# A recommendation model's forward pass: one tile's table lines fetched one by one, the left-over branch moved between engines, and another order for the last field

## The edit

All four direct fields of tile 14 come as single lines: 512 instead of 384. SyncE issues 304 (96 of them before the check for left-over terms, the rest behind it), ScalarE 112 at the start in lots of 28 and 96 more between its copies, four to a unit, with a unit for each load of 24 byte numbers. Byte numbers are read from places that are multiples of 16 bytes. GpSimd's list of gathers is one shorter. The check for left-over terms moves from VectorE to SyncE, and GpSimd would add them; TensorE adds the (zero) left-over tiles of every half when the half opens. The windows of W1 come with one DMA instead of 17. The last field is transposed without its squares' sum, which a matmul of its own adds to the last logit, and two filler matmuls ahead of the last tile's transposes are gone.

```diff
     SINGLE_TILE = TILES - 2
-    SINGLES = [(SINGLE_TILE, i) for i in range(3)]
+    SINGLES = [(SINGLE_TILE, i) for i in range(DIRECT)]
     assert (1 + F * V) * ROW < 1 << 24
-    BATCH = 32
-    BY_ACT = 32
+    BY_SP, SP_AHEAD, ACT_FIRST = 304, 96, 112
+    BATCH, ACT_BATCH = 32, 28
+    PER_UNIT, UNIT_BATCH = 4, 24
+    BETWEEN = len(SINGLES) * P - BY_SP - ACT_FIRST
+    BATCH_UNITS = 1 + UNIT_BATCH // PER_UNIT
+    assert ACT_FIRST % ACT_BATCH == 0 and BETWEEN % UNIT_BATCH == 0
+    assert all(n % 4 == 0 for n in (BY_SP, SP_AHEAD, BATCH, ACT_BATCH, UNIT_BATCH))
...
-    LEFT_AT = 11
-    LATE = 4
+    FINISH_FROM = 12
     FINAL = []
     for h in range(NH - 1):
-        FINAL += [max([CLOSES[h]] + [k + 2 for k in FINAL[-1:]] + [LEFT_AT + 1])]
+        FINAL += [max([CLOSES[h]] + [k + 2 for k in FINAL[-1:]] + [FINISH_FROM])]
...
+    BETWEEN_FROM = 2
+    BETWEEN_TO = BETWEEN_FROM + BATCH_UNITS * (BETWEEN // UNIT_BATCH)
...
+        last_logit = xt[N % 2][:, 0:1]
+
+        def logits(t, n):
+            return last_logit if t == TILES - 1 else logit_ps[:, t:t + n]
...
-        def fetch_singles(engine, start, stop):
-            numbers = [engine.alloc_register(f"number{b}") for b in range(BATCH)]
-            for j, (t, i) in enumerate(SINGLES):
+        def load_bytes(engine, numbers, first):
+            for j in range(first // P, (first + len(numbers) - 1) // P + 1):
                 engine.wait_ge(single_made[j], 16)
-                for first in range(start, stop, BATCH):
-                    engine.load(numbers, single_at[:, j * P + first:j * P + first + BATCH])
-                    for b in range(BATCH):
-                        byte = bass.RuntimeValue.of_register_unchecked(numbers[b], min_val=0, max_val=4 * F * V * ROW)
-                        engine.dma_start(direct[first + b:first + b + 1, t, i, :].bitcast(U8),
-                                         row_bytes[:, bass.ds(byte, 4 * ROW)]).then_inc(single_landed[j], 16)
+            engine.load(numbers, single_at[:, first:first + len(numbers)])
+
+        def fetch_single(engine, number, r):
+            j, p = divmod(r, P)
+            t, i = SINGLES[j]
+            byte = bass.RuntimeValue.of_register_unchecked(number, min_val=0, max_val=4 * F * V * ROW)
+            engine.dma_start(direct[p:p + 1, t, i, :].bitcast(U8), row_bytes[:, bass.ds(byte, 4 * ROW)]
+                             ).then_inc(single_landed[j], 16)
+
+        def fetch_singles(engine, start, stop, numbers):
+            for first in range(start, stop, len(numbers)):
+                n = min(len(numbers), stop - first)
+                load_bytes(engine, numbers[:n], first)
+                for b in range(n):
+                    fetch_single(engine, numbers[b], first + b)
...
-            sp.dma_start(w1_field[E:ROW + 1, D1:WIDE], ident[0:TERMS, 0:TERMS]).then_inc(w1_field_loaded, 16)
-            fetch_singles(sp, 0, P - BY_ACT)
+            sp.dma_start(w1_field[E:ROW, D1:WIDE - 1], ident[0:E + 1, 0:E + 1]).then_inc(w1_field_loaded, 16)
+            numbers = [sp.alloc_register(f"number{b}") for b in range(BATCH)]
+            fetch_singles(sp, 0, SP_AHEAD, numbers)
+
+            sp.wait_ge(left_zeroed, 1)
+            sp.wait_ge(left_known, 1)
+            left = sp.value_load(left_i[0:1, 0:1], min_val=0, max_val=B * S)
+            with sp.If(left > 0):
+                sp.wait_ge(left_filled, 1)
+            sp.sem_inc(left_ready, 1)
+            fetch_singles(sp, SP_AHEAD, BY_SP, numbers)
...
+            def add_left():
+                left_step(nc.gpsimd.tensor_scalar(left_place[:], places[:], 1 / P, (P - 1) / (2 * P), ALU.mult, ALU.add))
+                left_settle()
+                gp.wait_ge(left_tables_made, 2)
+                left_step(nc.gpsimd.tensor_scalar(left_col[:], left_place[:], ROUND, ROUND, ALU.add, ALU.subtract))
...
                                channel_multiplier=0, allow_small_or_imprecise_dtypes=True).then_inc(left_tables_made, 1)
-                gp.wait_ge(left_rows_made, 1)
-                for f in range(S):
-                    if f:
-                        gp.wait_ge(left_added, f)
-                    gp.dma_start(left_w1[:], W1[f * E:(f + 1) * E, :].unsqueeze(0).broadcast_to([P, E, D1])
-                                 ).then_inc(left_w1_loaded, 16)
-                    for t in range(TILES):
-                        fetch(left_in[:, t, :], left_row[:, t // HT, f, t % HT:t % HT + 1], left_landed)
+                add_left()
+            gp.sem_inc(left_filled, 1)
...
             def square_field():
                 dve.wait_ge(last_field_landed, 16)
-                step(nc.vector.tensor_tensor(last_field_squares[:], last_field[:, FM], last_field[:, FM], ALU.mult))
+                step(nc.vector.scalar_tensor_tensor(out=last_field_squares[:], in0=last_field[:, FM],
+                                                    scalar=square_scale[:, 0:1], in1=last_field[:, FM],
+                                                    op0=ALU.mult, op1=ALU.mult))
                 settle()
-                nc.vector.tensor_reduce(last_field[:, ROW:ROW + 1], last_field_squares[:], AX.X, ALU.add
+                nc.vector.tensor_reduce(last_field_square[:], last_field_squares[:], AX.X, ALU.add
                                         ).then_inc(last_field_squared, 1)
...
-                if k == LEFT_AT:
-                    dve.wait_ge(left_zeroed, 1)
-                    left = dve.value_load(left_i[0:1, 0:1], min_val=0, max_val=B * S)
-                    with dve.If(left > 0):
-                        add_left()
-                    dve.sem_inc(left_ready, 1)
...
                 elif kind == "field":
-                    pe.wait_ge(last_field_squared, 1)
-                    last = nc.tensor.matmul(xt[k % 2][0:ROW + 1, 0:P], lhsT=last_field[:], rhs=ident[:],
+                    pe.wait_ge(last_field_landed, 16)
+                    last = nc.tensor.matmul(xt[k % 2][0:ROW, 0:P], lhsT=last_field[:], rhs=ident[:],
                                             start=True, stop=True)
...
+            def add_left(h):
                 pe.wait_ge(left_ready, 1)
                 for t in range(HT * h, HT * (h + 1)):
-                    closing = stop and t == HT * (h + 1) - 1
                     last = nc.tensor.matmul(sums(h, all_rows, t, 1), lhsT=left_wide[:, t, :], rhs=ident[:],
-                                            start=False, stop=closing)
+                                            start=False, stop=False)
                 return last
...
-                        if opening and h >= LATE:
-                            last = add_left(h, False)
-                if k in FINAL[:LATE]:
-                    last = add_left(FINAL.index(k), True)
+                                                stop=h < NH - 1 and k == CLOSES[h] and h not in halves_of[k][j + 1:])
+                        if opening:
+                            last = add_left(h)
                 last.then_inc(first_done, 1)
...
-                    last = nc.tensor.matmul(logit_ps[:, i:i + 1], lhsT=ends[:, i * P:(i + 1) * P], rhs=out_weights[:],
-                                            start=True, stop=True)
+                    last = nc.tensor.matmul(logits(i, 1), lhsT=ends[:, i * P:(i + 1) * P], rhs=out_weights[:],
+                                            start=i < TILES - 1, stop=True)
                 last.then_inc(logit_done, 1)
 
-            def stay_busy(n):
+            def add_square():
+                pe.wait_ge(x_kept, N - 1)
+                pe.wait_ge(last_field_squared, 1)
+                nc.tensor.matmul(last_logit, lhsT=ident[:], rhs=last_field_square[:], start=True,
+                                 stop=False)
+
+            def stay_busy(n, blocks=4):
                 for _ in range(n):
-                    nc.tensor.matmul(tables[:], lhsT=ones_b[:], rhs=to_slot[:, 0:512 // P, :].rearrange("p s c -> p (s c)"),
-                                     start=True, stop=True)
+                    nc.tensor.matmul(tables[:, 0:blocks * P], lhsT=ones_b[:],
+                                     rhs=to_slot[:, 0:blocks, :].rearrange("p s c -> p (s c)"), start=True, stop=True)
...
             third(len(PARTS) - 2)
-            stay_busy(2)
             turn(N - 2)
             turn(N - 1)
             first(N - 2)
             first(N - 1)
-            stay_busy(1)
+            stay_busy(1, 2)
+            add_square()
             second(len(PARTS) - 1)
             stay_busy(1)
             third(len(PARTS) - 1)
...
-            for i, f in enumerate(LOWS):
-                act.dma_start(w1_win[TERMS:X_ROWS, i, 0:D1], W1[f * E:(f + WIN) * E, :]).then_inc(w1_loaded, 16)
+            windows = bass.AP(W1.tensor, W1.offset, [[D1, WIN * E], [E * D1, len(LOWS)], [1, D1]])
+            act.dma_start(w1_win[TERMS:X_ROWS, :, 0:D1], windows).then_inc(w1_loaded, 16)
```

(172 more changed lines are left out.)

## The program it belongs to

```python
B, F, V, E = (2048, 26, 12500, 16)
linear_term = fm_bias + lin_w[f_ix, idx].sum(axis=1)
e = fm_emb[f_ix, idx]
s = e.sum(axis=1)
sum_of_square = (s * s).sum(axis=-1)
square_of_sum = (e * e).sum(axis=(1, 2))
fm_out = linear_term + 0.5 * (sum_of_square - square_of_sum)
d = dnn_emb[f_ix, idx].reshape(B, F * E)
h = jax.nn.relu(d @ W1 + b1)
h = jax.nn.relu(h @ W2 + b2)
dnn_out = (h @ W3 + b3)[:, 0]
comb = jnp.stack([fm_out, dnn_out], axis=1)
return jax.nn.sigmoid((comb @ Wf + bf)[:, 0])
```

## The kernel as it stood

| | us |
|---|---|
| median of 3 runs | 146.95 (146.62 to 147.3) |
| profiled execution, its own time | 145.13 |
| its span in the trace | 143.4 |
| VectorE busy | 113.3 (79%) |
| GpSimd busy | 102.3 (71%) |
| TensorE matmuls busy | 83.1 (58%) |
| ScalarE busy | 35.1 (24%) |
| chain that ended last: GpSimd, issue, TensorE | 62%, 21%, 8% |

### Profiler output for the unedited kernel

The page is one execution under the profiler, slowest core; times in us unless marked ns, Lnnn a source line. Parts: engine busy times, 40 slices in busy tenths (PEclk is TensorE's granted clock), DMA queues, the critical chain, the costliest instruction groups (busy, mean ns, idle before and its releaser), DMA issues.

```text
span 143.4 us, 2582 instructions
## 1 busy us (share of the span) xinstructions
PE 83.1 (58%) x454; PEld 57.0 (40%) x454; DVE 113.3 (79%) x422; ACT 35.1 (24%) x76; POOL 102.3 (71%) x120
## 2 busy tenths in 40 slices
PE   0020000002303200899998499899997999979992
PEld 0000000002202200577775366666755676656541
DVE  3799999999999999999995687679794978356340
ACT  3300300000000000323333024434444334423541
POOL 5777777777777777777777777777777777777700
PEclk9999999999999999999999969999999999999999
DMA  3143211111111111111111111111111111111100
GB/s 85 9 68 62 41 15 19 17 15 15 10 15 15 19 19 15 17 13 12 15 17 17 17 15 14 17 12 17 14 15 15 21 14 12 17 19 14 14 9 2
DMA packets 8113, 2.82 MB, mean 20 GB/s; under 512 B 6247, under 2 KB 8071, under 8 KB 8093
## 3 DMA queue, kind: packets, MB, share of 16 engines
q0 software_dynamic: 3392, 1.80, 11.6%
q10 hardware_dynamic: 2928, 0.44, 1.7%
q1 hardware_dynamic: 1773, 0.38, 1.4%
HBM read 2.60 MB, written 0.01 MB: 18 GB/s over the span
## 4 chain that ended last, share of the span: by engine, by line
POOL 62%; issue 21%; PE 8%; DMA 3%; ACT 2%; DVE 1%; POOLq 0%; DVEq 0%
POOL direct L434 36%; POOL pool L434 26%; PE sums L987 2%; DMA direct<-in_rows,direct_row 2%; PE xt L944 2%; DMA idx_first<-in_r_idx 1%; PE sums L971 1%; PE end_bank L1009 1%; PE xt L932 1%; PE end_bank L1001 1%; ACT h L1098 1%; ACT ends L1104 1%; ACT x L1093 0%; PE tables L1015 0%; POOLq L452 0%
## 5 line engine op out<-in xcount | busy, mean ns | idle before, releaser
L434 POOL DMA_INDIRECT direct<-in_rows,direct_row x60 | 57.0, 949 | 19.0 <-issue 18.0
L434 POOL DMA_INDIRECT pool<-in_rows,pool_row x45 | 42.5, 943 | 13.7 <-issue 13.7
L944 PE MATMUL xt<-to_sample,pool 128*114 128x256 f32 x106 | 29.4, 402 | 2.6 <-DVE pool L826 2.6
L987 PE MATMUL sums<-x,w_win 114*82 114x256 f32 x106 | 28.7, 389 | 0.1
L1093 ACT COPY x<-xt 114x512 f32<-114x512 f32 (+3 forms) x37 | 19.1, 520 | 39.0 <-PE xt L944 27.6
L805 DVE TENSOR_SCALAR to_sample<-tables,sample 128x256 f32<-128x256 f32 x53 | 25.1, 474 | 0.0
L944 PEld LDWEIGHTS xt<-to_sample,pool 128*114 128x114 f32 x106 | 18.3, 185 | 10.2 <-issue 6.3
L987 PEld LDWEIGHTS sums<-x,w_win 114*82 114x82 f32 x106 | 16.0, 155 | 6.3 <-ACT x L1093 0.6
L820 DVE TENSOR_TENSOR pool<-tables,pool 128x192 f32<-128x192 f32 (+1 forms) x27 | 9.4, 350 | 5.6 <-issue 2.8
L659 DVE TENSOR_TENSOR to_slot<-slot_i,tables 128x3072 bf16<-128x3072 uint32 x4 | 13.4, 3345 | 0.0
L857 DVE TENSOR_SCALAR fm_line<-sums,fm_scale,fm_shift 18x256 f32<-18x256 f32 (+1 forms) x9 | 4.6, 511 | 11.0 <-PE sums L957 4.2
(11 more groups left out here) (150 smaller groups left out, 114.4 us busy)
## 6 DMA issues: line engine op xcount, KB each, us to landing
direct<-in_rows SPq DMA_DIRECT2D x288, 0.1 KB
direct<-in_rows ACTq DMA_DIRECT2D x96, 0.1 KB
direct<-in_rows,direct_row POOLq DMA_INDIRECT x60, 2.5
pool<-in_rows,pool_row POOLq DMA_INDIRECT x45, 2.5
w_win<-in_W ACTq DMA_DIRECT2D x17, 24.0 KB
idx<-in_r_idx SPq DMA_DIRECT2D x1, 208.0 KB, 2.7
w_rows<-in_W SPq DMA_DIRECT2D x1, 88.0 KB
single_at<-single_byte SPq DMA_DIRECT2D x3, 0.5 KB, 3.6
```

The costliest lines, as they stand in the source:

```text
L434: nc.gpsimd.indirect_dma_start(out=rows, out_offset=None, in_=rows_dram, in_offset=bass.IndirectOffsetOnAxis(ap=numbers, axis=0)).then_inc ...
L944: last = nc.tensor.matmul(xt[k % 2][0:X_ROWS, j * SPAN:(j + 1) * SPAN], lhsT=pool[:, v, TURN], rhs=to_sample[:, m % AHEAD, j, :], start=Tr ...
L987: last = nc.tensor.matmul(sums(h, all_rows, HT * h, HT), lhsT=w1_win[:, LOWS.index(low(c, h)), :], rhs=x[k % 2][0:X_ROWS, j * SPAN:(j + 1) ...
```

## Expected

GpSimd's gathers were taken to set the order up to tile 13, then SyncE's queue to delay tile 14. +1.5 for the late tail - 0.55 gained there = +0.95 us; forecast 147.8 us, range 146.0 to 150.0.

## Timing with the edit

The kernel now needs 1.1% more time.

| | before | changed |
|---|---|---|
| median, us | 146.78 (145.12 to 147.3, 4 runs) | 147.41 (146.74 to 147.78, 4 runs) |
| profiled execution / its span, us | 145.12 / 143.4 | 146.74 / 145.0 |
| TensorE's mean granted clock in it | 0.988 | 0.973 |

The ratio is 1.0112, 95% interval 1.0067 to 1.0156: slower by about 1.1%. The forecast was 147.8 us, 0.85 us above the 146.95 that it started from, and the measured 147.41 lies inside its range. Single executions of one kernel lie 2 us and more apart, so kernels are compared by ratios, which leave out executions more than 1.5% above the kernel's fastest.

A forecast was written before the change was run, and what follows sets the result against it.

The forecast's parts named there:

- The 2.83 us of the branch are worth about 0 at the finish: VectorE before tile 13: its 2.83 us lost to the branch are made up before the end, so removal gains about 0.
- Tile 14 comes 1.5 us late through SyncE's queue: SyncE's longer list: tile 14's last line is there at 135.1 us, so the tail starts some 1.5 us later.
- 135.1 - 132.67 - 0.6: Tile 14: last line there at 135.1 us, tile taken up before at 132.67, with about 0.6 us to spare.
- 5.4 + 1 + 1.5: SyncE's list: sixteen more lines 5.4 us, one more load of byte numbers about 1, the branch about 1.5.
- the prediction's own prices for the lines and the read: SyncE's queue: sixteen more single lines 5.4 us, at 0.336 each, and one more load of byte numbers about 1 us.
- The tail gains 0.55 us: TensorE at the end: two filler matmuls removed, 0.60 us by the trace, gain about 0.55 us.
- ScalarE's loads are hidden: ScalarE's 96 loads between its copies: about 32 us of issue over some 60 us, counted as hidden.

## Afterwards

### Why the prediction came out right, and for the wrong reason

- **Main cause.** The kernel became slower because taking VectorE's branch away brought TensorE early to a wait. At tile 13 VectorE, and TensorE behind it, have to wait for GpSimd's gathers, which come at nearly the same time as before. TensorE's wait there grew from 0.83 to 2.40 us, and behind it the granted clock was 0.50 (1.2 of 2.4 GHz) from 127 to 130 us, in work on which the end hangs: 4.07 us instead of 2.47, that is +1.60 us. That the branch's removal is enough for this was shown: without its branch, and otherwise unchanged, the kernel before took 148.64 us (ratio 1.0168, 1.0100 to 1.0237), with a wait of 5.01 us and half clock in it and behind it; 2.0 of the 3.2 us that its profile's span grew by lie there, 1.3 in an output store that landed late. That the wait is the way was shown by filler matmuls in it: the changed kernel with two fillers behind each of tile 13's four landings took 145.31 us, ratio 0.9947 (0.9904 to 0.9991), against 1.0112 without them. The Trainium skill (TensorE: Matmul & The Clock Gate, section "HAM oscillation — how this bites in real kernels") describes matmul bursts that start slow behind a wait for data; the trace agrees, with 0.50 behind the 2.40 us.
- **"The 2.83 us of the branch are worth about 0 at the finish" failed.** The slack was read rightly: tile 13 was taken up at 125.60 us against 125.45. But an earlier arrival was taken to be free, and its price was 1.60 us. The branch itself had put TensorE to half clock before the change too, behind a wait of 2.56 us at 81 us, where enough slack followed to hide it. The change moved that half clock from a place with slack to one without.
- **"Tile 14 comes 1.5 us late through SyncE's queue" failed.** This was the term that carried the forecast (its own numbers, 135.1 - 132.67 - 0.6, give 1.8), and it was sized too large. The last line was issued by 131.61 us, 7.05 us later than before (124.56) and not 8.5: the list began 0.46 us later, where 0.6 was forecast, and grew by 6.59 us, where 5.4 + 1 + 1.5 was. By the prediction's own prices for the lines and the read that leaves 0.2 us for the branch on SyncE, not 1.5, an estimate, since the branch has no row of its own. The line landed within 1.5 us, not 2. What the queue costs is seen where the clock held: with nine fillers in the wait and the fillers at the end put back, all loads in place, tile 14's lines were taken up 0.69 us later than before the change, TensorE transposed tile 14 at 134.56 us against 134.53, and the span was 143.4 us, as before. The spare time ahead of that transpose took the delay up.
- **"The tail gains 0.55 us" was right, and was mostly given back.** From the visits behind tile 13 to the last tile's first layer the changed kernel takes 0.58 us less. But in its profile the clock is at half again from about 140.7 us on, and the way to the sigmoid takes 3.05 us instead of 2.60. With the end's fillers of before put back on top of those behind tile 13's landings the ratio was 0.9964, without them 0.9947: no difference that these runs resolve. Whether that half clock comes from the missing fillers stays open: of four profiles without them three fell to 0.50 at the end and one kept 1.00, and the four with them all kept 1.00 up to the last sigmoid.
- **"ScalarE's loads are hidden" is not contradicted while TensorE is early.** With nine fillers in the wait and all loads in place the span was that of before. With VectorE slowed by two useless operations the clock held at 1.00, and the kernel still stayed slower than before (ratio 1.0055); but there GpSimd's gathers were slowed as well and tile 13 was taken up 1.37 us later, and four loads ahead of tile 13's copy cost only some 0.3 us, an estimate from the ends of that copy and of VectorE's part.
- **Sum.** +0.14 + 1.60 - 0.58 + 0.45 = +1.61 us of span, where +1.5 - 0.55 = +0.95 was forecast (and 0.85 added to the median). Sign and size agree by luck: one term that did not come stood in for another that was put at nothing.

Open: filler matmuls do not hold the clock in every execution. In one profile it fell to 0.50 with pauses of no more than 0.72 us between them, and in another it stayed at 1.00 behind a wait of 2.21 us; the length of the wait alone does not decide it in these runs.

### What to carry to other kernels

Making an engine faster in front of a wait whose end is fixed elsewhere is not free when TensorE is behind it: ask how long TensorE will then stand idle, and what follows on the critical path at half clock. Look for half-clock stretches in the profile before, and for what stall of today keeps TensorE from running into a longer one later. Here filler matmuls in the wait brought the ratio from 1.0112 to 0.9947, though not in every execution. And a delay that is put in as a test can reach more than the engine it is meant for: compare when the data came before reading the time.

### What the runs showed of the hardware

- Waits of TensorE of 2.40, 2.56 and 2.63 us were followed by a granted clock of 0.50 for some 3 us of work, one of 5.01 us by half clock already within the wait; waits of 0.83, 0.93 and 2.21 us in other profiles were not.
- A run-time branch cost VectorE 2.83 us of idle time. On SyncE 16 more single lines, one more read of byte numbers and the branch made the list only 6.6 us longer (118.70 against 112.11).
- Beside two VectorE operations of 128x1344 f32 (3.14 us together) two of GpSimd's gathers took 1.37 and 1.28 us instead of 0.95.
- The same 8 KB output store landed 1.4 us after its issue in one kernel's profile and 2.7 us in another's.
